# Second attention of a two-block vision tower: variances, keys and blend in another order, last stage's second tile in halves

## The diff under test

In the second attention:

- `variance(2,u)`, PE, moves from behind `values_by_key(1, ...)` to a place ahead of `values_by_key(0, ...)`; ACT's `keys_root(2,u)` moves with it, from behind the copies of `vr` to a place between the exponentials and the copies of `fPT`.
- POOL makes the keys of pass 2 (`later_keys_normed(2,u)`) ahead of its two value masks, not behind them.
- DVE does its two `values_spread(1,j)` ahead of the sums of pass 1, not behind them.
- `projection(("nc","k",3,0))` stands between the two `O` products of pass 1, not behind both.
- `variance(3,u)` leaves the end of pass 1. In pass 2 `variance(3,0)` stands behind `logits_of(2,0)` and `variance(3,1)` behind `query_variance(2)`; ACT's `keys_root(3,0)` and `keys_root(3,1)` stand around `queries_root(2)`.
- DVE's `later_keys(3,1)` moves from the middle of pass 2 to behind the queries of pass 3.
- The two instructions that scale the kept output leave `convergence()`: the first stands behind the products of heads and sums, the second behind the copies of the turned heads.
- `fills()` is reordered to match.

In the last stage the operand of tile 1 is made in two pieces of three blocks, with a wait of PE for each.

```diff
 def fills():
     for a in (1, 2, 3):
         f.append((("fS", a, 0), "dve"))
+        if a == 2:
+            f.append((("nv", 3, 0), "act"))
...
         if a == 1:
             f.extend((("vt", u), "act") for u in us)
+            f.extend((("nv", 2, u), "act") for u in us)
...
 # POOL
             for a in (2, 3):
                 for u in range(2):
+                    later_keys_normed(a, u)
+                if a == 2:
+                    for j in range(2):
+                        emptied(pool, ("vr", 1, j))
...
 # ACT
             for a in (1, 2, 3):
+                if a == 2:
+                    keys_root(3, 0)
                 queries_root(a)
+                if a == 2:
+                    keys_root(3, 1)
...
                 for u in us:
                     exponentials(a, u)
+                if a == 1:
+                    for u in us:
+                        keys_root(2, u)
                 for u in us:
                     fprobs_turned(a, u)
...
 # DVE
-                for f in range(KD):
-                    v = pass_out[1][:, :, f * P:(f + 1) * P]
-                    ins = dve.tensor_scalar(v, v, dfs[:, 3:4], c_late[:, f:f + 1], ALU.mult, ALU.add)
-                link(ins)
+            def kept_pass(f):
+                v = pass_out[1][:, :, f * P:(f + 1) * P]
+                return mark(dve.tensor_scalar(v, v, dfs[:, 3:4], c_late[:, f:f + 1], ALU.mult, ALU.add))
...
+                if a == 1:
+                    for j in range(2, 4):
+                        values_spread(1, j)
                 for u in us:
                     dve.wait_ge(fexp_done, 2 * (a - 1) + u + 1)
...
-                elif a == 2:
-                    for u in us:
-                        later_keys(3, u)
+                if a == 2:
+                    later_keys(3, 0)
...
+                elif a == 3:
+                    emptied(dve, ("O", 3, 1))
+                    kept_pass(0)
...
+                if a == 2:
+                    later_keys(3, 1)
+                elif a == 3:
+                    after(kept_pass(1))
...
-            pieces = [(o, o + 2, 0) for o in range(0, FC, 2)] + [(0, FC, t) for t in range(1, TT)]
+            pieces = [(o, o + 2, 0) for o in range(0, FC, 2)] + [(o, o + 3, 1) for o in (0, 3)] + [(0, FC, t) for t in range(2, TT)]
...
 # PE
                 logits_of(a, 0)
+                if a == 2:
+                    variance(3, 0)
                 query_variance(a)
+                if a == 2:
+                    variance(3, 1)
                 logits_of(a, 1)
...
+                    for u in us:
+                        variance(2, u)
                     for u in us:
                         emptied(pe, ("vt", u))
...
                 for u in us:
+                    if a == u == 1:
+                        projection(("nc", "k", 3, 0), composed[3])
                     emptied(pe, ("fPT", a, u))
...
+                    elif t == 1 and o % 3 == 0:
+                        pe.wait_ge(o_ready, 4 + o // 3)
                     elif o == 0:
-                        pe.wait_ge(o_ready, FC // 2 + t)
+                        pe.wait_ge(o_ready, 4 + t)
```

More of the change, by code:

```diff
@@ L157, in fills @@
         f.append((("fS", a, 0), "dve"))
+        if a == 2:
+            f.append((("nv", 3, 0), "act"))
         f.append((("fV", a), "act"))
+        if a == 2:
+            f.append((("nv", 3, 1), "act"))
         f.append((("fS", a, 1), "dve"))
@@ L171, in fills @@
             f.extend((("vr", 1, j), "act" if j < 2 else "dve") for j in range(4))
-            f.extend((("nv", 2, u), "act") for u in us)
         if a == 3:
             f.append((("df",), "dve"))
-        f.extend((("O", a, u), "dve") for u in us)
+        f.append((("O", a, 0), "dve"))
+        if a == 1:
+            f.append((("nc", "k", 3, 0), "act"))
+        f.append((("O", a, 1), "dve"))
         if a > 1:
             f.append((("fw", 2 * a - 1), "late"))
-        if a == 1:
-            f.append((("nc", "k", 3, 0), "act"))
         f.extend((("OT", a, u), "dve") for u in us)
@@ L184, in fills @@
             f.append((("nc", "k", 3, 1), "act"))
-            f.extend((("nv", 3, u), "act") for u in us)
     f.extend((("out", 3, u), "dve") for u in us)
@@ L692, in _, with later_keys_normed @@
                 spread(1, u, range(POOL_HEADS[0]))
[L693 to L697, removed]
+            def later_keys_normed(a, u):
+                pool.wait_ge(keys_rooted, KEYS[a, u] + 1)
+                pool.wait_ge(fkeys_spread, KEYS[a - 1, u] + 1)
+                pool.wait_ge(fkeys_spread_dve, KEYS[a - 1, u] + 1)
+                pool.tensor_tensor(keys_n[:, u, 0:CF], cen[:, KEYS[a, u] - 2, :], rsd[:, KEYS[a, u] % NR, :],
+                                   ALU.mult).then_inc(keys_normed_pool, 1)
             for a in (2, 3):
                 for u in range(2):
[L700 to L704, removed]
+                    later_keys_normed(a, u)
+                if a == 2:
+                    for j in range(2):
+                        emptied(pool, ("vr", 1, j))
+                        v = fvalsT[:, 1, 4 * j:4 * j + 4, :].rearrange("p m (h d) -> p m h d", h=NH)
+                        pool.tensor_tensor(v, v, head_of[:, :].unsqueeze(1).unsqueeze(3).to_broadcast([P, 4, NH, HD]),
+                                           ALU.mult).then_inc(values_masked, 1)
                 for u in range(2):
@@ L1028, in _ @@
                     keys_squared_(3, 1)
-                    for u in us:
-                        keys_root(3, u)
             for n in range(6, 9):
@@ L1633, in _ @@
                 link(ins)
-                if a == 1:
-                    for j in range(2, 4):
-                        values_spread(1, j)
-                elif a == 2:
-                    for u in us:
-                        later_keys(3, u)
-                else:
+                if a == 2:
+                    later_keys(3, 0)
+                elif a == 3:
                     convergence()
@@ L2307, in _ @@
                     values_by_key(1, range(4))
-                    for u in us:
-                        variance(2, u)
                 if a == 3:
@@ L2327, in _ @@
                     full(ins)
-                if a == 1:
-                    projection(("nc", "k", 3, 0), composed[3])
-                elif a == 2:
+                if a == 2:
                     weight_turned(3)
-                else:
+                elif a == 3:
                     weight_turned(5)
@@ L2347, in _ @@
                     projection(("nc", "k", 3, 1), composed[3])
-                    for u in us:
-                        variance(3, u)
             for u in us:
```

4 lines of the change are left out of this document (2 added, 2 removed).

## What the kernel has to compute

```python
q, k, v = (shp(q), shp(k), shp(v))          # 16 heads of 16 numbers
qcur, kcur, vcur = (q, k, v)
for it in range(3):                          # three passes
    ql = qcur[:, :, :E] @ Wlq.T + blq
    kl = kcur[:, :, :E] @ Wlk.T + blk
    vl = vcur[:, :, :E] @ Wlv.T + blv
    qs = _ln(ql, lnc_w) * tscale
    ks_ = _ln(kl, lnd_w)
    logits = jnp.einsum('bhqd,bhkd->bhqk', qs, ks_) * sm_scale
    ai = jnp.einsum('bhqk,bhkd->bhqd', jax.nn.softmax(logits, axis=-1), vl)
    diff = jnp.mean(jnp.abs(iter_out - prev))
    attn_out = jnp.where(done, attn_out, iter_out)
    done = done | (diff < thr + fac * diff) & (it > 0)
    qcur = qcur + iter_out
    kcur, vcur = (kl, vl)
```

## Baseline

| what | us |
|---|---|
| median of 3 runs | 275.0 (273.24 to 276.76) |
| the profiled execution | 274.8 |
| its span, first to last instruction | 273.0 |
| PE busy in the span | 244.3 |
| DVE busy | 197.8 |
| ACT busy | 111.1 |
| POOL busy | 54.6 |

### One profiled run, no edit

How to read it: one execution, slowest core, us unless ns; L and a number is a source line. 1 busy time by engine, 2 the same in 40 slices (tenths; PEclk the granted TensorE clock), 3 DMA queues, 4 the chain that set the end, 5 groups by cost and what they waited for, 6 DMA issues and landing times.

```text
span 273.0 us, 5571 instructions
## 1 busy us (share of the span) xinstructions
PE 244.3 (90%) x2165; PEld 200.0 (73%) x2165; DVE 197.8 (72%) x486; ACT 111.1 (41%) x265; POOL 54.6 (20%) x113
## 2 busy tenths in 40 slices
PE   4999989898999999999999999988978899946794
PEld 3888769798886877777786787667757677726582
DVE  1876876299543677897879895879585667998871
ACT  2581461235427611111113365657342475968000
POOL 7872521035100020000000042697000000000000
PEclk9999977955999999999999999999999999995999
DMA  6949850000001800000000000000000000000002
GB/s 179 285 98 298 231 192 2 2 2 0 5 2 22 325 2 0 0 0 2 0 0 1 0 2 0 4 2 2 2 1 2 0 0 0 0 0 2 1 13 76
DMA packets 14428, 12.01 MB, mean 44 GB/s; under 512 B 2952, under 2 KB 13859, under 8 KB 14403
## 3 DMA queue, kind: packets, MB, share of 16 engines
q1 hardware_dynamic: 14333, 11.62, 14.5%
q10 hardware_dynamic: 70, 0.05, 0.1%
HBM read 11.05 MB, written 0.61 MB: 43 GB/s over the span
## 4 chain that ended last, share of the span: by engine, by line
PE 71%; DVE 17%; ACT 6%; issue 4%; POOL 1%; ACTq 0%; DVEq 0%; POOLq 0%
PE bank L1858 47%; PE bank L1944 5%; PE bank L2028 4%; PE bank L2397 4%; PE bank L2061 2%; PE bank L1853 2%; PE bank L2092 2%; DVE big L1757 2%; DVE keys_n L1745 1%; DVE small L1554 1%; PE bank L2075 1%; DVE big L1754 1%; DVE big L1814 1%; DVE big L1809 1%; PE bank L2003 1%
## 5 line engine op out<-in xcount | busy, mean ns | idle before, releaser
L1858 PE MATMUL bank<-xT,big 128*128 128x296 f32 (+1 forms) x192 | 46.4, 392 | 0.4 <-DVE keys_n L1577 0.4
L1858 PEld LDWEIGHTS bank<-xT,big 128*128 128x128 f32 x192 | 34.2, 190 | 10.3 <-issue 0.7
L687 POOL TENSOR_SCALAR big<-keys_n,k_w 128x256 f32<-128x256 f32 x24 | 16.0, 683 | 63.0 <-DVE keys_n L1577 63.0
L895 ACT ACTIVATE cen<-bank 128x296 f32<-128x296 f32 x20 | 8.3, 418 | 45.1 <-PE bank L1858 41.2
L1858 PE MATMUL bank<-xT,fT 128*128 128x296 f32 (+12 forms) x96 | 24.6, 416 | 0.5 <-DVE xT L1716 0.5
L1858 PE MATMUL bank<-big,cur 128*128 128x256 f32 (+1 forms) x100 | 23.2, 380 | 0.7 <-DVE cur L1464 0.7
L1858 PEld LDWEIGHTS bank<-xT,fT 128*128 128x128 f32 x96 | 17.2, 191 | 7.0 <-issue 1.8
L1858 PEld LDWEIGHTS bank<-big,cur 128*128 128x128 f32 (+1 forms) x100 | 18.1, 182 | 4.6 <-DVE cur L1464 1.1
L1853 PE MATMUL bank<-ident,ones 128*128 128x128 f32 x88 | 15.5, 342 | 5.8 <-POOL rsd L582 4.0
L1477 DVE SCALAR_TENSOR_TENSOR h<-bank,route,h 128x256 f32<-128x256 f32 (+1 forms) x40 | 17.0, 478 | 3.0 <-PE bank L1858 3.0
L1853 PEld LDWEIGHTS bank<-ident,ones 128*128 128x128 f32 x88 | 14.2, 249 | 6.3 <-POOL rsd L582 4.0
(11 more groups left out here) (332 smaller groups left out, 510.4 us busy)
## 6 DMA issues: line engine op xcount, KB each, us to landing
big<-in_x SPq DMA_DIRECT2D x3, 576.0 KB, 7.9
big<-in_L_ffn_w_gate SPq DMA_DIRECT2D x2, 512.0 KB, 6.9
big<-in_L_ffn_w_up SPq DMA_DIRECT2D x2, 512.0 KB, 6.9
big<-in_L_ffn_w_down SPq DMA_DIRECT2D x1, 1024.0 KB, 5.6
small<-in_L_tok_lin_w SPq DMA_DIRECT2D x3, 256.0 KB, 5.5
small<-in_L_ffn_w_gate SPq DMA_DIRECT2D x1, 768.0 KB, 4.6
small<-in_L_ffn_w_up SPq DMA_DIRECT2D x1, 768.0 KB, 6.5
small<-in_L_ffn_w_down SPq DMA_DIRECT2D x1, 768.0 KB, 7.8
```

The lines of the kernel that those rows point to most:

```text
L687: ins = pool.tensor_scalar(fkeys[a - 1][:, u, :, n, :], keys, k_w[:, a - 1, n:n + 1], 1.0, ALU.mult, ALU.mult)
L895: empty(act.activation(silu[:, c, :], b[:, 0:HP], ACT.Silu))
L1858: ins = pe.matmul(out_, a_, b_, start=(n == 0), stop=(n == len(pairs) - 1))
```

## On the chip

Change in run time: -0.8%.

The changed kernel ran in 273.1 us (median of 20 runs, all but one from 271.38 to 275.04), the kernel before beside it in 275.1 (median of 20, all but one from 273.24 to 277.12). The one run of each that lies far outside (470.21 and 831.34) hardly moves its median. The ratio of the runs is 0.992, with an interval of 0.990 to 0.995: a gain of about 2 us that a bound of 2 per cent calls no change. The profiled execution had 271.4 with a span of 269.6, against 274.8 and 273.0 before. That is 3.4 less, and 1.6 of it has nothing to do with the change: the first logits of pass 1, which come ahead of everything that was moved, stood at 164.12 before and stand at 162.52 now. So I measure stretches with fixed ends in the program instead of totals: the "attention" from the first logits of pass 1 to the end of the blend, and the "last stage" from DVE's first sign to the last sum with `h`.

The account below looks back on a forecast made before the run. Seven tenths of the chain was PE's, none DMA's, so edits pay only where PE waits. Pass 2 1.2 (holding pass 1's 0.25), blend 0.6 and last stage 0.45 sum to 2.25: 274.8 to 272.5, range 270.2 to 275.0.

Parts of the forecast that it names:

- second product with the values: Pass 1, PE: starts at about 175.7 instead of 175.93, nearly level with POOL's masks at 175.5; gain 0.25.
- first logits of pass 2: PE, pass 2: without the third keys' two variances ahead, they start at 180.5 instead of 182.60, 2.1 earlier.
- two variances put back: PE, pass 2: third keys' variances return one by one ahead of the second logits, four matmuls, costing 0.88.
- second logits of pass 2: PE, pass 2: move from 184.64 to 183.4, a gain of 1.2 that holds pass 1's 0.25.
- blend: Pass 3, DVE: two scalings, 0.73, leave the place ahead of the heads' products; gain 0.6 (0.4 to 0.73).
- last stage: Tile 1's operand in halves removes PE's wait; tile 2 starts near 260.85 instead of 261.3; gain 0.45 (0.2 to 0.5).
- The port rule: Pass 2: DVE two-input and POOL instructions reading SBUF exclude each other; POOL's margin before second logits shrinks from 1.8 to 1.1.
- The reordered banks: Pass 2: reordered fills make the second transposed block wait for DVE's scaled logits; costed at nothing (0 to 0.2).
- ACT's margin: Pass 2: third keys' last root ends at 184.5, output copies begin at 185.2; margin 0.7.
- POOL was not the bound: Rival: POOL's products end after the second logits' 183.4, or stretched masks delay the second product; 273.0 to 274, chance 0.12.
- The moved roots and masks: Rival: ACT's moved roots or POOL's masks take over the wait in passes 1 and 2; 273.4 or 273.7, chance 0.15.
- The clock over the last product: Rival: a 6.8 us half-clock stretch on PE covers the last product, costing 3.4; 275.9, chance 0.07.

Follow-up runs that it names:

- with the projection behind: Changed kernel with the third keys' first projection behind both products with the values, as before: attention 41.06 us against 41.32.
- the kernel in which POOL lets it go first: Changed kernel with one added wait: POOL's fifth key product of pass 2 waits for DVE's first key product; attention 41.04 us against 41.32.
- The kernel with the variances back: Changed kernel with the third keys' variances and roots back at the end of pass 1: attention 42.19 us against 41.32, last stage 15.49.
- the blend and last stage alone: Kernel before with only the blend's and the last stage's edits: attention 42.07 us against 42.82, last stage 15.49 against 15.83.
- the kernel with the masks first: Changed kernel with POOL's two value masks ahead of pass 2's keys, as before: attention 41.35 us against 41.32.
- the second variances back: Changed kernel with variances and roots of pass 2's keys, and POOL's order, as before: attention 41.59 us, 0.27 more than the changed kernel.

## Afterwards

### Why the prediction was right, and where it was not

The forecast of 272.5 stands beside a median of 273.1; the bound of 2 per cent was not reached, as the sum said. By its terms:

| term | forecast | measured |
|---|---|---|
| second product with the values | 0.25 earlier | 0.05 earlier |
| first logits of pass 2 | 2.1 earlier | 1.61 earlier |
| two variances put back | 0.88 | 0.96 |
| second logits of pass 2 | 1.2 earlier | 0.65 earlier |
| blend | 0.6 | 0.75 |
| last stage | 0.45 | 0.34 |

- **Pass 2: right in its mechanism, nearly twice too large (1.2 for 0.65).** The square did leave the front, and that is worth 0.87 by itself. The step that failed is the one that let all of pass 1 shift by 0.25 and the order behind it stay "the old one". The second product came only 0.05 earlier: the first product and the projection ahead of it, 9.62 to 11.76 from the logits, ended 0.18 later than I had put them (175.7, which is 11.58 from the logits); 0.14 of that lies ahead of the first product, which I had put at 173.6, 9.48 from the logits. POOL's masks would not have let the full 0.25 through either: where they alone decide, with the projection behind, the second product starts at 11.71, which is 0.10 earlier than before. And DVE's key product ahead of the copies grew from 0.95 to 1.23, which is 0.28 by the kernel in which POOL lets it go first. 0.20 and 0.28 make 0.48 of the 0.5 between 2.1 and 1.61; shifts of under 0.1 on the way, which cancel, are left out. I had weighed the meeting of DVE and POOL for POOL's margin alone and entered DVE's side at its old length.
- **The port rule.** The rows show that each side waits for the other: DVE's product 1.23 instead of 0.95, POOL's two 1.63 instead of 0.92. That agrees with the Trainium skill, "SBUF — State Buffer", section "Who interferes with whom", where such a DVE instruction and a POOL one exclude each other. The prediction's words "for the whole instruction" are not met exactly: before, the POOL product that began at 177.12 had 0.14 of its 0.47 left when DVE's began at 177.45, and DVE's still took 0.95; the profile's spans on POOL are rough, so this may lie in them. My price for POOL, 0.55 for a meeting, came from ten products in 4.97 that weren't all undisturbed; by 0.46 each, ten take 4.6, and two meetings cost (6.03 - 4.60) / 2 = 0.72 each. POOL's margin was large all the same (2.4).
- **Between the second logits and pass 3** another 0.11 came back: DVE's first maximum of pass 3 stood 31.01 from the logits before and stands at 30.25, 0.76 earlier, where the second logits were 0.65 earlier. The kernel with the variances back shows it too (against the blend and last stage alone, 0.24 late at the second logits and 0.12 at the end). It stands at the copies of the turned heads, 7.35 behind the second logits before (191.99 - 184.64) and 7.24 now (189.63 - 182.39): before, the heads' products followed DVE's two key products at once, and now the second of them waits 0.27 for PE (188.83). I had taken the place that DVE's moved key product leaves as nothing, of 0 to 0.3; that this is the place was not tried alone. The product itself is hidden where it stands now: the maximum behind it still waits 0.20 for PE.
- **Blend: right, 0.15 too small.** The two scalings cost more than their 0.73 ahead of the products, as DVE also waited there for the constant: from the constant to the products were 203.50 - 202.46 = 1.04, and are 0.14 now. Of these 0.90, 0.15 go to the scalings where they stand now, beyond the waits that hide them.
- **Last stage: right, 0.11 too large.** Tile 2 starts 257.81 - 250.85 = 6.96 after the first sign, against 7.37 by the forecast's count of matmuls before: 0.41. Its 36 matmuls then took 8.01 instead of 36 x 10.60 / 48 = 7.95. The wait ahead of tile 2 that the halves were to bring is there, 0.22 of the forecast 0.4.
- **Costs put at nothing.** The reordered banks cost nothing that a wait in these rows shows, and ACT's margin was 0.76 where 0.7 was forecast.
- **The rivals.** POOL was not the bound. The moved roots and masks were close: without the projection between the products, the masks hold the second one (0.97 of waiting, to 11.71, against 11.76 with the projection), and "nearly level" was so. The clock over the last product did not occur; it ran at 8.01 / 36 = 0.22 a matmul in every kernel here.

The span of the profiled execution was 3.4 shorter, more than the sum of 2.25, and would have looked like a confirmation with a surplus. The stretches show that the change's own part is 1.84. That the median came within 0.6 of the forecast is in part luck: the runs of the changed kernel spread over 3.7, and the errors of the terms partly cancel, 0.55 and 0.11 too much (second logits, last stage) against 0.15 and 0.11 too little (blend, and what came back ahead of pass 3).

The rows of the kernel before on which the blend and the last stage rest, from DVE's timeline: the constant of the blend, the heads' products and the first sign of the last stage, to be set beside 200.10, 200.24 and 250.85 of the changed kernel above.

```profile
202.46 0.23 DVE L1566 TENSOR_SCALAR c_late<-cst,dfs 128x2 f32<-128x2 f32 x1
...
203.50 0.76 DVE L1646 TENSOR_TENSOR probs<-bank,fsum 128x256 f32<-128x256 f32 x2
...
253.92 0.48 DVE L1809 SCALAR_TENSOR_TENSOR big<-big,qs,small 128x256 int32<-128x256 f32 x1
```

### What to carry to other kernels

When an edit shifts work on one engine, look at what the other engines run in that instant, not only at who waits: an instruction may keep its place and still grow, and if a copy that PE needs stands behind it, PE pays. Put what the bounding engine waits for ahead of what it doesn't need yet, on every engine of the chain. And when an effect is smaller than the spread of whole runs, measure it between two instructions that stand on either side of the edit.

### What the runs showed of the hardware

**PE's clock ahead of the change.** The 1.6 by which the two profiled executions differ before the change begins is PE's clock. In the kernel before, PE was granted half (1.2 of 2.4 GHz) for 6.80 from 37.20 on; in the changed one for 3.40 from 38.70 on, in a program that is the same up to there, and PE was busy for 5.94 of 6.80 and for all of 3.40. Stretches, columns as in the earlier trace rows, of before and then of the changed kernel:

```profile
37.20:44.00 6.80, 5.94 (x80) 4.90 (x84) 5.14 (x20) 1.63 (x6) 2.26 (x3) 0.50 0.15 50
54.20:67.90 13.70, 13.05 (x119) 12.60 (x115) 13.04 (x35) 5.72 (x13) 5.92 (x8) 0.50 0.00 1
```

```profile
38.70:42.10 3.40, 3.40 (x64) 3.40 (x59) 2.37 (x7) 0.00 (x0) 2.19 (x3) 0.51 0.03 5
52.40:66.10 13.70, 13.21 (x123) 12.77 (x119) 12.96 (x35) 5.55 (x13) 5.85 (x8) 0.50 0.01 1
```

Half of the 3.4 that the first stretch is shorter is 1.7, and 1.6 was seen. The changed kernel profiled once more had a first stretch of 6.80 again (from 36.90 on), and its first logits stood at 164.19, 0.07 from those of the kernel before: the 1.6 goes with the execution, not with the edit. In the kernel with the masks first the second stretch lasts 17.1, and pass 1's first logits stand at 165.79:

```profile
54.20:71.30 17.10, 16.18 (x227) 15.76 (x227) 14.75 (x40) 6.41 (x14) 7.51 (x10) 0.51 0.01 2
```

Over the executions profiled here the first logits lay between 162.5 and 166.4, twice what the change is worth, with no edit ahead of them.

**DVE and POOL.** That a DVE instruction can take 0.28 longer, 1.23 for 0.95, by falling 0.05 behind the start of a POOL instruction instead of 0.33 behind it, was not expected. An edit elsewhere which moves DVE by some hundredths can thereby win or lose a large part of what it was worth: 0.28 of 0.56 with the second variances back, and most of the 0.26 with the projection behind both products.
